# Gated cross-attention with a routed feed-forward on one core: twelve expert tiles before the routing closes, values kept in SBUF, all closing loads issued in a row, and half of the first normalisation on ScalarE

## The chip, the cores and the metric

One core of one Trainium2 chip. The metric is the device time of one execution in microseconds, median of several runs. Everything below that has a time comes from one profiled execution or from the timed runs named with it.

## What is computed

Thirty-two batches of 128 tokens, width 128. Each batch attends with 16 heads of width 8 to its own context of 128 rows of width 96, then every token goes to its two best of eight experts. Cut to what matters:

```python
def _L0_xattn_ref(query, key_value, Wq, bq, Wk, bk, Wv, bv, Wo, bo):
    q = (query @ Wq + bq); k = (key_value @ Wk + bk); v = (key_value @ Wv + bv)   # 16 heads of 8
    attn = jnp.clip(jnp.einsum('bhqd,bhkd->bhqk', q, k) * scale, -CLAMP, CLAMP)
    x = jnp.einsum('bhqk,bhkd->bqhd', jax.nn.softmax(attn, axis=-1), v)
    return x @ Wo + bo
def _L0_ffn_ref(x, Wg, W1, b1, W2, b2):
    P = softmax(x @ Wg); the two largest of eight are kept and made to sum to one (P_norm)
    h = jax.nn.gelu(jnp.einsum('bsd,edf->ebsf', x, W1) + b1, approximate=False)   # F = 512
    y_e = jnp.einsum('ebsf,efd->ebsd', h, W2) + b2
    return jnp.einsum('ebsd,bse->bsd', y_e, P_norm)
x = x + jnp.tanh(g_xattn[0]) * _L0_xattn_ref(_layernorm(x), ctx_768, ...)
x = x + jnp.tanh(g_ffn[0]) * _L0_ffn_ref(_layernorm(x), ...)
```

## The kernel before

The program is written by hand, engine by engine: each engine has one list of instructions in a fixed order, and semaphores make one engine wait for another. Nothing is reordered, so an instruction that waits holds everything behind it on its engine. There are four stages.

**Projection** (`project_*`). Eight groups of four batches go through a software pipeline: the helper `pipeline` takes a list of (lag, stage), and at step t runs every stage on group t minus its lag, in the order of the list. For a group, VectorE takes the statistics (`stats`), GpSimd the inverse deviation (`rstd`), VectorE normalises the four batches (`norm`, L343), TensorE transposes them (`x_t`, L442), ScalarE copies the transposes out, TensorE multiplies by the weights (`context_products` for keys and values, `queries`), and the float32 queries and keys are cut into three bfloat16 parts by ScalarE, VectorE and GpSimd in turn. TensorE also runs `find_nan` (L456) at lag 3, after the products of its step; ScalarE's `key_value` (L488) waits for the count of `find_nan` of the group two before. SP stores parts and values to DRAM and loads them back in the layout of the attention: `load_key_stack` and `load_query_stack` bring in one pair of batches each (two batches, four SBUF buffers, `QKB`). The four buffers are cleared first, by VectorE (one pair) and GpSimd (three pairs), `clear_queries` L251 and `clear_keys` L247.

**Attention** (`attend_*`). One loop over the step t, a batch per step, with other work of earlier and later batches in the same step. Scores for the row maxima run three steps ahead (`AHEAD`); the maxima go to DRAM and back into the query stack (`move_maxima`, L739 and L742), then the shifted scores, the exponentials (`exps`, L953), the clamps on GpSimd (L1214) and on VectorE (`clamp_low`, L1005), and the product with the values (`values`, L821). Values are loaded from DRAM by pair (`load_v`). After a batch's output projection the residual is formed, and once a group of tokens is ready (four batches; the last two groups have two) it is routed in the same loop: variance, `rstd` on GpSimd (L1209), `shift` on VectorE (L1024), the second normalisation on ScalarE (`x2_norm`), transposes, logits, ranks, positions. Constants `U_RSTD` to `U_SCAT` say how many steps after the last batch of a group each of these runs. GpSimd writes each token's row twice into a queue in DRAM, one region per expert (`scatter_rows`, L1186).

**Experts.** When every token has its place, VectorE computes a table (`make_table`, L1242 to L1265): for each of 39 tiles of 256 rows its expert and its first row. SP and ScalarE pad the ends of the eight regions (`pad_ends`, L1271). Then, per tile: SP loads rows (`rows`, L1320) and weights (`weights`, L1327 and L1328, four buffers), TensorE transposes (L1352), multiplies (`first` L1364), ScalarE applies gelu (L1401), TensorE multiplies again (`second` L1380), VectorE adds the bias and multiplies by the row's weight, GpSimd scatters the answers (L1456). SP's `weights(t)` waits until the second product of tile t-4 is done.

**Closing.** SP loads the two answers of every token, eight groups, two buffers (`answers_sync`, L1475), VectorE adds both to the residual, and ScalarE's queue stores (L1484). SP's load of a group waits until VectorE is done with the group two before.

## Time and profile before

| | us |
|---|---|
| median of 3 runs | 516.05 |
| lowest, highest | 514.45, 520.89 |
| profiled execution | 516.83 |
| its span, first to last instruction | 514.80 |
| mean granted TensorE clock, share of full speed | 0.863 |

The profiled execution is 2.03 us longer than its span, and 0.78 us over the median.

### The profile page before, as it was taken

The page shows a single profiled execution, that of the slowest core. Times are in us where ns is not written, and L with a number is a line of the kernel's source. Part 1 is how long each engine was busy: PE and PEld are TensorE (multiplying, and loading weights), DVE is VectorE, ACT ScalarE, POOL GpSimd, SP SyncE. Part 2 cuts the span into 40 slices and gives each one's busy share as a digit, 9 for nine tenths or more (in the row PEclk, how much of TensorE's full clock was granted, in tenths as well). Part 3 has the DMA queues.
Part 4 walks back from the last instruction along what each step waited for, and adds up shares of the span by engine and source line. Part 5 has one row for each costly group of instructions (what it writes and reads, how often), then busy time and mean ns, then how long its engine had stood idle before and what let it go on. Part 6 is the DMA issues. An engine that isn't in the chain of part 4 may idle for free.

```text
span 514.8 us, 11390 instructions
## 1 busy us (share of the span) xinstructions
PE 375.0 (73%) x3729; PEld 311.3 (60%) x3731; DVE 293.1 (57%) x860; ACT 222.2 (43%) x421; POOL 269.7 (52%) x363
## 2 busy tenths in 40 slices
PE   1778645488878787879786750299999999999200
PEld 0545413376657676758674630199999999999200
DVE  6899746266877787877783455124344343434144
ACT  2453420265757575665665521054434343444000
POOL 9585531135356777775767557125454545455400
PEclk9987875599998999997998755599999999999755
DMA  5557887134444456635311004667777777774276
GB/s 150 163 158 215 256 252 200 26 98 110 130 108 127 133 156 177 185 107 152 94 44 33 17 26 138 162 179 202 215 213 224 208 212 217 207 225 132 88 226 208
DMA packets 84735, 79.48 MB, mean 154 GB/s; under 512 B 14850, under 2 KB 71910, under 8 KB 82374
## 3 DMA queue, kind: packets, MB, share of 16 engines
q1 hardware_dynamic: 71384, 51.74, 36.3%
q10 hardware_dynamic: 8750, 17.57, 11.9%
q0 software_dynamic: 4544, 9.45, 5.5%
q8 instruction: 31, 0.51, 0.4%
q14 instruction: 26, 0.21, 0.1%
HBM read 55.99 MB, written 22.74 MB: 153 GB/s over the span
## 4 chain that ended last, share of the span: by engine, by line
PE 46%; DVE 13%; POOL 13%; DMA 9%; issue 8%; ACT 6%; SPq 2%; ACTq 1%; POOLq 0%; DVEq 0%
PE bank L1380 14%; PE sc L1364 13%; PE bank L821 4%; POOL queue_rows L1186 4%; ACT zE L953 4%; DMA zE<-answer_rows 3%; PE sc L788 3%; DVE mx L993 3%; DVE xn L343 3%; PE sc L775 2%; DMA row_maxima<-mrow 2%; POOL zE L1214 2%; PE bank L1352 2%; POOL rs L1209 2%; POOL rs L390 1%
## 5 line engine op out<-in xcount | busy, mean ns | idle before, releaser
L1456 POOL DMA_INDIRECT answer_rows<-kst,dest x78 | 74.7, 957 | 85.5 <-issue 65.8
L1401 ACT ACTIVATE kst<-sc,bias 128x256 f32<-128x256 f32 x156 | 63.2, 470 | 100.9 <-PE sc L1364 100.5
L1186 POOL DMA_INDIRECT queue_rows<-stage,idx x64 | 64.4, 1006 | 26.0 <-issue 26.0
L1380 PEld LDWEIGHTS bank<-kst 128*128 128x128 f32 x624 | 75.7, 192 | 1.9
L1380 PE MATMUL bank<-kst 128*128 128x128 f32 x624 | 75.8, 275 | 0.0
L953 ACT ACTIVATE zE<-sc,lift,alive 128x1024 f32<-128x1024 f32 x64 | 73.5, 1199 | 4.9 <-PE sc L788 4.9
L1364 PE MATMUL sc<-qst,kst 128*128 128x256 f32 x312 | 75.6, 386 | 0.0
L993 DVE TENSOR_REDUCE mx<-sc 128x8 f32<-128x1024 f32 x64 | 75.1, 1215 | 0.0
L1214 POOL TENSOR_SCALAR zE<-zE 128x1024 f32<-128x1024 f32 x64 | 55.0, 863 | 31.9 <-ACT zE L953 30.5
L1364 PEld LDWEIGHTS sc<-qst,kst 128*128 128x128 f32 x312 | 57.5, 195 | 6.3
L788 PE MATMUL sc<-qst,kst 128*128 128x128 bf16 x512 | 42.2, 239 | 17.0 <-DMA qst<-row_maxima 11.7
L1414 DVE COPY qst<-bank 128x256 f32<-128x256 f32 x39 | 16.6, 425 | 66.6 <-PE bank L1352 66.6
L775 PE MATMUL sc<-kst,qst 96*128 96x128 bf16 x512 | 43.3, 236 | 11.5 <-ACT zE L953 8.9
L788 PEld LDWEIGHTS sc<-qst,kst 128*128 128x128 bf16 x512 | 33.4, 107 | 28.0 <-issue 15.9
L821 PE MATMUL bank<-zE,vst 128*9 128x128 f32 x1024 | 37.4, 291 | 14.8 <-DVE zE L1005 14.7
L775 PEld LDWEIGHTS sc<-kst,qst 96*128 96x128 bf16 x512 | 34.5, 105 | 19.9 <-issue 18.3
L821 PEld LDWEIGHTS bank<-zE,vst 128*9 128x9 f32 x1024 | 26.8, 95 | 18.8 <-issue 17.6
L945 ACT ACTIVATE oS<-bank 128x512 f32<-128x512 f32 x32 | 19.0, 593 | 30.5 <-PE bank L821 30.5
L1352 PE MATMUL bank<-ident,qst 128*128 128x128 f32 x78 | 15.6, 284 | 19.2 <-DMA qst<-queue_rows 18.6
L1199 POOL TENSOR_TENSOR mm<-mm 128x16 f32<-128x16 f32 x32 | 7.5, 236 | 40.0 <-DVE mm L1000 39.8
L1431 DVE TENSOR_TENSOR qst<-bank,out_bias 128x256 f32<-128x256 f32 x39 | 16.6, 424 | 19.9 <-issue 14.4
L1044 DVE SCALAR_TENSOR_TENSOR x_res<-bank,tg,x_res 128x128 f32<-128x128 f32 x32 | 11.2, 350 | 28.6 <-PE bank L830 28.2
(160 smaller groups left out, 583.3 us busy)
## 6 DMA issues: line engine op xcount, KB each, us to landing
kst<-in_L_ffn_W SPq DMA_DIRECT2D x78, 256.0 KB, 3.1
qst<-q_parts ACTq DMA_DIRECT2D x12, 576.0 KB
kst<-k_parts ACTq DMA_DIRECT2D x36, 192.0 KB
qst<-queue_rows SPq DMA_DIRECT2D x39, 132.0 KB, 2.7
zE<-answer_rows SPq DMA_DIRECT2D x16, 256.0 KB, 3.8
k_parts<-parts SPq DMA_DIRECT2D x16, 192.0 KB, 2.6
q_parts<-parts SPq DMA_DIRECT2D x16, 192.0 KB, 3.5
v_ones<-vp SPq DMA_DIRECT2D x8, 288.0 KB, 2.9
```

What stands on the lines that cost most here:

```text
L775: i = pe.matmul(sc[n][:, h * S:(h + 1) * S], q[0:K_SCORES, n * H // 2 + h, cols], k[0:K_SCORES, n * H // 2 + h, cols], start=True, stop=True)
L788: i = pe.matmul(sc[n][:, h * S:(h + 1) * S], k[:, n * H // 2 + h, cols], q[:, n * H // 2 + h, cols], start=True, stop=True)
L821: i = pe.matmul(pv_ps[strip:strip + VW, c * S:(c + 1) * S], vst[b // 2 % 2][:, b % 2, h * VW:(h + 1) * VW], zE[b % 2][:, h * S:(h + 1) * S ...
L953: act.activation(zE[b % 2][:, n * 2 * BANK:(n + 1) * 2 * BANK], sc[n][:, :], ACT.Exp, bias=lift[:, 0:1], scale=alive[:, 0:1]).then_inc(s_e ...
L993: v.tensor_reduce(mx[b % 2][:, n * H // 2:(n + 1) * H // 2], sc[n][:, :].rearrange("p (h s) -> p h s", s=S), X, ALU.max).then_inc(s_sr, 1)
L1186: gp.indirect_dma_start(out=queue, out_offset=bass.IndirectOffsetOnAxis(ap=idx[g % SG][:, j, n:n + 1], axis=0), in_=stage[g % SG][:, j, n, ...
L1214: gp.tensor_scalar(z, z, E_TOP, E_LOW, ALU.min, ALU.max).then_inc(s_clampA, 1)
L1352: i = pe.transpose(xT2[:, j * P:(j + 1) * P], xt[t % TB][:, j, 0:D], ident[:, :])
L1364: i = pe.matmul(h_ps[p][f // 2][:, (f % 2) * TP:(f % 2 + 1) * TP], w1t[t % WB][:, f * P:(f + 1) * P], xT[p][:, :], start=True, stop=True)
L1380: i = pe.matmul(y_ps[p][:, j * D:(j + 1) * D], hidT[p][:, f, j * P:(j + 1) * P], w2t[t % WB][:, f, :], start=(f == 0), stop=(f == FT - 1))
L1401: i = act.activation(hidT[p][:, f, :], h_ps[p][f // 2][:, (f % 2) * TP:(f % 2 + 1) * TP], ACT.Gelu, bias=bias[t % TB][:, f:f + 1])
L1456: gp.indirect_dma_start(out=answer, out_offset=bass.IndirectOffsetOnAxis(ap=dest[k][:, j:j + 1], axis=0), in_=y[k][:, j, :], in_offset=Non ...
```

## The change

- **Routing and experts.** The stages of the routing move one step later, except statistics and `rstd`; `shift` moves from the end of a step to behind the maxima of the next; `x2_norm` runs in one step, two batches ahead of `values_copy` and two at its end. After five of the nine groups `early_table` (end of step 30) gives twelve tiles that are already full; the remaining 27 come from `final_table` (end of step 37). The tile loop is cut into steps, and from step 33 on each engine runs one step of it at the end of each attention step. Early tiles share one PSUM bank for their second product. SP pads all eight regions itself, ahead of tile 12, and the table load for gelu is no longer issued ahead.
- **Values** stay in SBUF (`v_ones`); their store and reload are gone.
- **Projection.** ScalarE normalises the last two batches of each group, as the last stage of its step; three buffers of parts instead of two (`KB`); three pairs of stacks are cleared by VectorE at the start, the fourth and the pad rows by GpSimd at step -1 of the attention; first loads come one step earlier and the fourth pair is loaded at step 0 of the attention.
- **Closing.** The answers of all eight groups have a buffer each; SP issues the sixteen loads in a row (the later four wait for the count of the group four before), and VectorE adds in place.

```diff
             def first_keys(b, k, g):
-                if b % 2 == 0 and b // 2 < 2:
+                if b % 2 == 0 and b // 2 < QKB - 1:
                     load_key_stack(sp, b // 2)
-                elif b in (4, 5):
-                    load_key_stack(sp, b - 2)
...
-            pipeline(sp, [(-2, load), (2, store_key), (1, store_value), (3, store_query),
-                          (6, store_bias), (5, first_keys), (5, first_queries)], NG, XB)
+            pipeline(sp, [(-2, load), (2, store_key), (3, store_query),
+                          (6, store_bias), (4, first_keys), (4, first_queries)], NG, XB)
...
                 if begun(b - 1):
                     v.wait_ge(s_xT, b - 1)
-                for j in range(GB):
+                    v.wait_ge(s_xn_a, b - 1)
+                v.scalar_tensor_tensor(nm1[k][:, :], mv1[k][:, :, 0], -1.0, rs1[k][:, :], ALU.mult, ALU.mult).then_inc(s_nm1, 1)
+                for j in range(GB // 2):
...
+            def norm(b, k, g):
+                if begun(b - 1):
+                    act.wait_ge(s_xT, b - 1)
+                act.wait_ge(s_nm1, b + 1)
+                for j in range(GB // 2, GB):
+                    i = act.activation(xn[k][:, j, :], x_res[:, b * GB + j, :], ACT.Identity,
+                                       bias=nm1[k][:, j:j + 1], scale=rs1[k][:, j:j + 1])
+                i.then_inc(s_xn_a, 1)
...
-            pipeline(act, [(1, x_copy), (0, context_copy), (1, key_value), (2, query)], NG, XB)
+            pipeline(act, [(1, x_copy), (0, context_copy), (1, key_value), (2, query), (0, norm)], NG, XB)
...
-            clear_queries(v, 0)
-            v.wait_ge(s_vconst, 2)
-            clear_keys(v, 0)
+            v.memset(v_ones[:, :, :, DH:VW], 1.0).then_inc(s_vconst, 1)
+            v.wait_ge(s_vconst, 3)
+            for i in range(QKB - 1):
+                clear_queries(v, i)
+                clear_keys(v, i)
...
-        U_RSTD, U_X2, U_X2T, U_LG, U_POS, U_SCAT = 2, 2, 3, 4, 5, 6
-        LAST = B - 1 + U_SCAT + GB
+        U_RSTD, U_X2, U_X2T, U_LG, U_POS, U_SCAT = 2, 3, 4, 5, 6, 7
+        LAST = B - 1 + U_SCAT
+        EARLY_G, EARLY, EARLY_AT, FIRST_TILE = 4, 12, 30, B + 2
...
+                if t == 0:
+                    load_query_stack(sp, QKB - 1)
+                    load_key_stack(sp, QKB - 1)
...
+                g = group_at(t, U_RSTD + 1)
+                if g is not None:
+                    shift(g)
                 g = group_at(t, U_LG)
...
-                g = group_at(t, U_RSTD)
-                if g is not None:
-                    shift(g)
+                if t == EARLY_AT:
+                    early_table(v)
+                if t == LAST - 1:
+                    final_table(v)
+                experts_vector(v, t - FIRST_TILE)
...
+        def late_fills_pool(gp):
+            clear_queries(gp, QKB - 1)
+            clear_keys(gp, QKB - 1)
+            gp.memset(padrow[:, :, :], 0.0).then_inc(s_fill, 1)
...
             for t in range(NT):
+                if t == 0:
+                    sp.wait_ge(s_table, 2)
+                    sp.wait_ge(s_z, halves(B - 5, 1))
+                    for i in range(SG):
+                        sp.wait_ge(s_scat[i], scattered(EARLY_G - (EARLY_G - i) % SG))
+                if t == EARLY:
+                    pad_ends(sp, range(E))
+                    sp.wait_ge(s_pad, 16 * E)
+                    sp.wait_ge(s_idle, 16)
+                    for i in range(SG):
+                        sp.wait_ge(s_scat[i], scattered(NR - 1 - (NR - 1 - i) % SG))
+                    sp.wait_ge(s_table, 4)
                 rows(t)
-                if t >= 2:
-                    weights(t)
...
+                weights(t)
...
-                if t > 1:
+                if 0 < t < EARLY:
+                    pe.wait_ge(s_ysum, t)
+                if t > EARLY + 1:
                     pe.wait_ge(s_ysum, t - 1)
...
-            def load(b, k, g):
-                if begun(b - 1):
-                    sp.wait_ge(s_final, b - 1)
+            def load(b):
+                if b >= YB:
+                    sp.wait_ge(s_y12[b % YB], 32)
```

## Rows read from the trace of the kernel before

**Rows 1.** The page's slices, forty of 12.87 us: TensorE and its clock.
```profile
PE   1778645488878787879786750299999999999200
PEclk9987875599998999997998755599999999999755
```
**Rows 2.** Timeline, TensorE: start, length, line; last values, first tile, two later tiles.
```profile
295.97 1.90 PE L821 MATMUL bank<-zE,vst 128*9 128x128 f32 x32 [1.47 <-DVE zE L1005]
...
332.47 3.62 PE L1364 MATMUL sc<-qst,kst 128*128 128x256 f32 x8
...
343.71 1.89 PE L1364 MATMUL sc<-qst,kst 128*128 128x256 f32 x8
...
470.59 1.89 PE L1364 MATMUL sc<-qst,kst 128*128 128x256 f32 x8
```
**Rows 3.** Timeline between routing and experts: table load, table's first and last chained steps, pads.
```profile
311.27 1.28 ACT L988 ACT_TABLE_LOAD   x1
...
314.18 0.19 DVE L1244 SCALAR_TENSOR_TENSOR n_e<-count,qbase 1x8 f32<-1x8 f32 x1
...
315.28 4.12 SPq L1271 DMA_DIRECT2D queue_rows<-padrow  x4
...
317.24 0.17 DVE L1265 TENSOR_SCALAR table<-rows_f 1x39 int32<-1x39 f32 x1
```
**Rows 4.** DMA issues, page's part 6: count, KB each, median us to landing.
```profile
queue_rows<-padrow SPq DMA_DIRECT2D x4, 132.0 KB, 3.9
```
**Rows 5.** Timeline, SP's closing loads: start, length from first to last issue.
```profile
485.75 20.58 SPq L1475 DMA_DIRECT2D zE<-answer_rows  x16
```
**Rows 6.** Windows, 2 us of the closing; last columns: clock, DMA share, GB/s.
```profile
500.00:502.00 2.00, 0.00 (x0) 0.00 (x0) 0.00 (x0) 0.00 (x0) 0.00 (x0) 0.50 1.04 312
```
**Rows 7.** Timeline of the projection, TensorE's transposes and checks, ScalarE's step.
```profile
39.41 1.08 PE L442 MATMUL sc<-ident,xn 128*128 128x128 f32 x4 [2.58 <-DVE xn L343]
...
46.40 0.60 ACT L488 ACTIVATE parts<-bank 128x512 bf16<-128x512 f32 x1 [4.74 <-PE sc L456]
...
47.94 0.70 ACT L504 ACTIVATE qfull<-bank,bq_s 128x512 f32<-128x512 f32 x1
...
53.46 0.63 PE L442 MATMUL sc<-ident,xn 128*128 128x128 f32 x4 [2.23 <-DVE xn L343]
...
56.54 0.59 PE L456 MATMUL sc<-parts,zeros_b 128*128 128x512 bf16 x2
...
59.45 0.88 PE L442 MATMUL sc<-ident,xn 128*128 128x128 f32 x4 [2.32 <-DVE xn L343]
```
**Rows 8.** Groups of instructions, 0 to 75 us: busy, mean ns; idle ahead.
```profile
L343 DVE TENSOR_SCALAR xn<-x_res,mv,rs 128x128 f32<-128x128 f32 x32 | 24.1, 967 | 4.3 <-POOL rs L390 4.0
```
**Rows 9.** Timeline, the clears of the stacks on GpSimd and VectorE.
```profile
3.24 4.85 POOL L247 COPY kst<-minus_col 128x2048 f32<-128x2048 f32 x1
...
5.19 1.16 DVE L247 COPY kst<-minus_col 128x2048 f32<-128x2048 f32 x1
...
11.35 1.88 POOL L247 COPY kst<-minus_col 128x2048 f32<-128x2048 f32 x1
```
**Rows 10.** Timeline around the start of the attention.
```profile
71.90 0.69 ACT L502 ACTIVATE parts<-bank,bq_s 128x512 bf16<-128x512 f32 x1 [4.78 <-DMA q_parts<-parts]
...
73.47 1.06 PE L775 MATMUL sc<-kst,qst 96*128 96x128 bf16 x8
...
100.99 1.90 PE L821 MATMUL bank<-zE,vst 128*9 128x128 f32 x32
```
**Rows 11.** The chain that ended last: start, length, what; the first row maxima.
```profile
81.89 11.81 DMA row_maxima<-mrow
```
**Rows 12.** Waits, 100 to 300 us: who for whom, total us, times, longest.
```profile
DVE nm L1024 <- POOL rs L1209: 13.6, 8, 2.0
```
**Rows 13.** Timeline, TensorE: values of two batches that follow each other.
```profile
173.35 1.06 PE L821 MATMUL bank<-zE,vst 128*9 128x128 f32 x32
...
180.26 1.06 PE L821 MATMUL bank<-zE,vst 128*9 128x128 f32 x32 [1.67 <-DVE zE L1005]
```

More of the change, by code:

```diff
@@ L193, in build @@
         rs1 = [sb(f"rs1_{i}", [P, GB]) for i in range(XB)]
+        nm1 = [sb(f"nm1_{i}", [P, GB]) for i in range(XB)]
         xn = [sb(f"xn{i}", [P, GB, D]) for i in range(XB)]
@@ L198, in build @@
         rest = [[sb(f"rest{a}{i}", [P, GT]) for a in range(2)] for i in range(XB)]
-        parts = [[sb(f"parts{a}{i}", [P, NP3, GT], BF16) for a in range(2)] for i in range(XB)]
-        vp = [sb(f"vp{i}", [P, GB, H, VW]) for i in range(XB)]
+        parts = [[sb(f"parts{a}{i}", [P, NP3, GT], BF16) for a in range(2)] for i in range(KB)]
+        v_ones = sb("v_ones", [P, B, H, VW])
         nan_sum = sb("nan_sum", [P, 1])
@@ L239, in build @@
         s_nan = sem("s_nan")
-        q_out = [sem(f"q_out{i}") for i in range(XB)]
-        k_out = [sem(f"k_out{i}") for i in range(XB)]
-        v_out = [sem(f"v_out{i}") for i in range(XB)]
+        q_out = [sem(f"q_out{i}") for i in range(KB)]
+        k_out = [sem(f"k_out{i}") for i in range(KB)]
         s_alive = sem("s_alive")
@@ L585, in constants_tensor @@
             pe.wait_ge(s_load, SMALL)
-        vst = [sb(f"vst{i}", [P, 2, H * VW]) for i in range(2)]
         mx = [sb(f"mx{i}", [P, H]) for i in range(2)]
@@ L630, in build @@
         t_end = sb("t_end", [1, E])
+        early_count = sb("early_count", [1, E])
+        taken_end = sb("taken_end", [1, E + 1])
+        taken = sb("taken", [1, E + 1])
+        step = sb("step", [1, E])
+        left = sb("left", [1, E])
+        first_row = sb("first_row", [1, 1])
         ones_e = sb("ones_e", [1, E])
@@ L970, in attend_scalar @@
                     normalised_copy(t - 2)
-                g = group_at(t, U_X2 + 1)
+                g = group_at(t, U_X2)
                 if g is not None:
-                    for j in range(GB // 2, SIZE[g]):
+                    for j in range(min(GB // 2, SIZE[g])):
                         x2_norm(g, j)
@@ L984, in attend_scalar @@
                 if g is not None:
-                    for j in range(min(GB // 2, SIZE[g])):
+                    for j in range(GB // 2, SIZE[g]):
                         x2_norm(g, j)
-            act.wait_ge(s_pex, NR)
-            act.activation(gelu_ready[:, :], eps[:, 0:1], ACT.Gelu)
+                if t >= FIRST_TILE and t - FIRST_TILE < NT:
+                    experts_scalar(act, t - FIRST_TILE)
         def attend_vector(v):
@@ L1214, in clamp_low @@
                 gp.tensor_scalar(z, z, E_TOP, E_LOW, ALU.min, ALU.max).then_inc(s_clampA, 1)
-            for t in range(-AHEAD, LAST + 1):
+            for t in range(-AHEAD, LAST + GB):
                 g = group_at(t, U_RSTD + 1)
@@ new lines, in early_table @@
+            v.wait_ge(s_t, 12)
+            v.tensor_scalar(table[:, 0, 0:n], exp_f[:, 0:n], E - 1.0, None, ALU.min).then_inc(s_table, 1)
+            v.wait_ge(s_t, 14)
+            v.scalar_tensor_tensor(rows_f[:, 0:n], iota_t[:, 0:n], float(TP), moved_by[:, 0:n], ALU.mult, ALU.add).then_inc(s_t, 1)
+            v.tensor_tensor(step[:, :], taken[:, 1:E + 1], taken[:, 0:E], ALU.subtract).then_inc(s_t, 1)
+            v.wait_ge(s_t, 15)
+            v.tensor_scalar(table[:, 1, 0:n], rows_f[:, 0:n], float(QROWS - TP), None, ALU.min).then_inc(s_table, 1)
@@ L1379, in second, with experts_scalar @@
                     for f in range(FT):
-                        i = pe.matmul(y_ps[p][:, j * D:(j + 1) * D], hidT[p][:, f, j * P:(j + 1) * P], w2t[t % WB][:, f, :],
+                        i = pe.matmul(y_ps(t)[:, j * D:(j + 1) * D], hidT[p][:, f, j * P:(j + 1) * P], w2t[t % WB][:, f, :],
                                       start=(f == 0), stop=(f == FT - 1))
                 i.then_inc(s_y, 1)
-            for t in range(-1, NT + 1):
-                if t + 1 < NT:
-                    rows_t(t + 1)
-                if 0 <= t < NT:
-                    first(t)
-                if 0 <= t - 1 < NT:
-                    second(t - 1)
-        def experts_scalar(act):
+            if 0 <= t + 1 < NT:
+                rows_t(t + 1)
+            if 0 <= t < NT:
+                first(t)
+            if 0 <= t - 1 < NT:
+                second(t - 1)
+        def experts_scalar(act, t):
             def gelu(t):
@@ L1404, in gelu, with experts_vector @@
                         i.then_inc(s_gelu, 1)
-            for t in range(NT):
-                gelu(t)
-        def experts_vector(v):
+            gelu(t)
+        def experts_vector(v, t):
             def x_copy(t):
@@ L1506, in _ @@
                 attend_sync(sp)
-                pad_ends(sp, range(0, E // 2))
                 experts_sync(sp)
@@ L1515, in _ @@
                 attend_tensor(pe)
-                experts_tensor(pe)
+                for t in range(LAST, FIRST_TILE + NT + 1):
+                    experts_tensor(pe, t - FIRST_TILE)
             @block.scalar
@@ L1523, in _ @@
                 attend_scalar(act)
-                pad_ends(act, range(E // 2, E))
-                experts_scalar(act)
+                for t in range(LAST, FIRST_TILE + NT):
+                    experts_scalar(act, t - FIRST_TILE)
                 answers_scalar(act)
@@ L1533, in _ @@
                 attend_vector(v)
-                make_table(v)
-                experts_vector(v)
+                for t in range(LAST, FIRST_TILE + NT + 2):
+                    experts_vector(v, t - FIRST_TILE)
                 answers_vector(v)
```

229 lines of the change are left out of this document (117 added, 112 removed).

## The prediction

> **What bounds the kernel now.** I read the page's slices first: counted from 0, TensorE is always busy in slices 26 to 36, less so in the projection and the attention, and does nothing in slice 24 and in the last two [rows 1]. So there are four stages with four limits, and no share of the whole span says what a change is worth. The tile stage is TensorE's own: first products of tiles stand (470.59 - 343.71) / 34 = 3.73 us apart [rows 2], 145.5 us for 39 tiles. Nothing in the change makes a tile cheaper; what can be gained there is a start under cover of the routing. Between the last values at 295.97 and the first tile at 332.47 lie 36.5 us [rows 2]. Next I looked at the timeline of the closing, where DMA alone works, at the projection, where I followed who waits for whom round one group, at the chain of waits around the first row maxima, and at the list of waits in the attention.
>
> **The sum's base.** The profiled execution: 516.83 us, which is its span of 514.80 and 2.03 around it; it lies 0.8 above the median.
>
> **Projection and start of the attention.** Removed: half of VectorE's normalisation, 32 instructions of 967 ns now [rows 8], and GpSimd's clears beside it. Transposes of the last groups come (59.45 - 39.41) / 3 = 6.7 us apart [rows 7]. But ScalarE's new `norm` stands last in its step, and so makes a ring that was not there. TensorE's `x_t` of a group now waits for that `norm`; ScalarE's `norm` stands behind its `key_value` and `query`; `key_value` waits for `find_nan`, which TensorE runs at the end of the step that `x_t` of the group before begins. Once round, at the full clock: `x_t` to the end of `find_nan`, 53.46 to 57.13, 3.67 us; ScalarE from `key_value` to its last query pass, 46.40 to 48.64, 2.24 us; two normalisations of 128 columns, taken as 0.5 (below the 0.70 of one 512-column pass); hand-overs 0.15: 6.55 us [rows 7]. With TensorE at half its clock the first part is 39.41 to 46.40, 6.99 us, and the ring 9.9 [rows 7]. TensorE idles some 2.3 us in each round, as it does now: after 2.58 us of idling the group ran at half, after 2.23 at full, after 2.32 it changed within the group [rows 7]. I take the mean of half-speed groups at about a third, 7.65 us. VectorE's six clears of 1.16 us [rows 9] replace one pair there and a slow share with GpSimd; they put the first group some 1 us later. The last `x_t` so comes about 4 us later than 59.45. Against it stands ScalarE's wait of 4.78 us for the store of the parts [rows 10], which the third buffer takes away. First scores: unchanged at about 73.5 [rows 10].
>
> Then the gain. The first store of row maxima took 11.81 us to land [rows 11], because pairs two and three of queries and keys (1.15 MB each) and 0.29 MB of values had been issued before it. Pair three and the values are no longer ahead of it. Bounds: 11.81 again, or 2.4 like a small transfer alone (an estimate); with half of the bytes gone and the rest issued earlier I take 4, a gain of 8. The cover has an edge: GpSimd clears the fourth pair and the pad rows before its first clamps. Two passes of 1.88 us [rows 9] and some 2 for the pad rows start about 10 us after the first scores and end near 90 us; the first clamps would be due at about 91. If the passes take 4.85 [rows 9], the attention starts 5 us later. The 4.85 was measured beside VectorE's own clears, the 1.88 beside other work. The Trainium skill ("SBUF — State Buffer", Who interferes with whom) says that a VectorE copy in a two-port mode blocks GpSimd entirely and that a reduction never does; that agrees with 4.85 beside copies, and beside the maxima it would leave 1.88, by the other row the sum would be 5 us worse. Term: **-8** (from -13.5, the ring at 6.55, to +3, the ring at 9.9).
>
> **Attention steps.** VectorE waits eight times, 13.6 us in all, for GpSimd's inverse deviation before `shift` [rows 12]; the step that holds it takes 6.91 us between values, 1.67 of which TensorE spends waiting for the clamp behind that `shift` [rows 13]. With `shift` behind the next maxima that wait goes. What is late next is ScalarE: its first two `x2_norm` now stand ahead of `values_copy` and need the `shift` that runs behind two reductions. Bounds: nothing, as ScalarE waits for the values there anyway, or the same 1.7 us; I take 0.7 for each of eight groups. `early_table` adds a run of small dependent operations like today's, 3.2 us from 314.18 to 317.41 [rows 3], to VectorE's step 30, with `clamp_low` and the next values behind it; that step has no maxima, so I count 1.0. Moving values to SBUF takes a load per two batches off SP; no wait for it stands in this stage, so I count it at nothing. Term: -13.6 + 5.6 + 1.0 = **-7** (from -13 to 0).
>
> **The gap.** Counted from the last values V = 295.97. Now tile 0 starts at V + 36.5, its first product runs at half the clock (3.62 against 1.89) [rows 2], and tile 12 starts at V + 36.5 + 1.7 + 12 x 3.73 = V + 83. After: from V to the table, 18.2 us [rows 2, 3], lie four and a half steps of routing, about 4 us each. Tile 0 comes two and a half steps after V: V + 10.5. Steps 34 to 37 hold one tile each and the routing of the last two groups, in turn on every engine: ScalarE's switch between exponential and gelu (1.28 us a load [rows 3], two more than now), `final_table` on VectorE ahead of the next tile's copy, `x2_copy` behind a gelu. A step costs between 3.73 (all routing hidden) and 7.7 (none); I take 6.3, as each engine's routing stands in front of a tile's work. Tile 4 then starts at V + 36 (V + 25 to V + 41), tile 12 at V + 66, a gain of 17.
>
> The seam takes most of that back. SP comes to `pad_ends` only after `weights(11)`, which waits for the second product of tile 7. Tile 12's transposes are run ahead of tile 11's products, so TensorE needs those rows two tiles, 7.5 us, later. In that time SP must issue tile 11's weights (1 us), eight pads at 1.2 us (four took 4.12 [rows 3]; today the other four go out on ScalarE's queue beside them), 9.4 us, see them land, 3.9 [rows 4], and load the rows, 132 KB again, some 3: 17.3 us. TensorE stands for 9.8 us, and starts again at half clock, 1.7 as above. Bounds: 5 (faster issues and landings) to 14. Term: -17 + 11.5 = **-5.5** (from -17 to +4).
>
> **Closing.** From 485.75 [rows 5] to the end 29.05 us. Sixteen loads and eight stores of 256 KB are 6.29 MB, 217 GB/s on average, while the best stretches move 312 with all DMA engines busy [rows 6]. Issued in a row, 20.2 us at that rate, some 2 for the first landing and 1.3 for the last sum and store: 23.5. Term: **-5.5** (from -1, if the stores still come last, to -7.5).
>
> Sum: 516.83 - 8 - 7 - 5.5 - 5.5 = 490.8; against the median 0.8 less: **490**.
>
> **The rivals.**
> *The ring runs at half clock.* Every round starts after some 2.3 us of idling; if each falls to 1.2 GHz, the projection term is +3 instead of -8: 501. For it speaks that two of three groups in rows 7 were caught, against it that those were in another order of work. The Trainium skill ("TensorE: Matmul & The Clock Gate", HAM oscillation) describes such a loop, in which a wait in every pass makes every pass start cold; by that rule the time would be this 501, and the trace agrees in part, with granted clocks of 0.7 to 0.8 in slices 2 to 5 [rows 1].
> *The seam is hidden.* SP's pads overlap tiles 8 to 11 after all: another 11 us, 479.
> *No more than the closing and a bit.* The change doesn't start tiles early in effect: steps 34 to 37 cost the full 7.7, the seam 14, and the ring is slow: -5.5 for the closing, -7 for the attention, +3 and +2: 509.
> *Slower.* The early tiles share one PSUM bank, and VectorE and ScalarE put routing between their products; if that leaves gaps in which TensorE's clock falls to half and stays there, each such tile costs 3.73 more. With all twelve, 45 us: 535. It decides from seven tiles on (26 / 3.73). Against it: the first tile today was slow for one product only [rows 2].
>
> **How the numbers follow.** Forecast 0.57; ring at half clock 0.16; seam hidden 0.12; only the closing and a bit 0.09; slow tiles 0.06. The range leaves out the last two: 474 (the hidden seam with a ring at full clock, -5) to 506. A measurement of this kernel tells 2%, 10.3 us, from no change: faster 0.85, same 0.09, slower 0.06.
>
> **What would show it.** In the profile after: `x_t` rows about 7.6 apart and waiting for ScalarE; the first row maxima landing in about 4 us; no wait of `shift` on GpSimd; tile products from about 12 us after the last values, with a hole of some 10 us ahead of tile 12's transposes while SP issues eight pads; the closing in 23 to 24 us. I am wrong if the hole is missing, if the projection ends more than 5 us off, or if early tiles run at 7 us throughout.

## The result and the profile after

| | before | after |
|---|---|---|
| median (lowest, highest) | 515.25 (512.57, 520.89), 4 runs | 495.73 (488.51, 501.95), 4 runs |
| ratio after to before, 95% interval | | 0.954 (0.942 to 0.966) |
| profiled execution, span | 516.83, 514.80 | 501.95, 500.0 |

The change made the kernel faster by 4.6%. The ratios here and below leave out runs that were over 1.5% above the fastest of their kernel; with all runs the two medians stand at 0.962. 495.7 lies 5.7 us above the forecast of 490 and inside its range. The profiled execution after is the slowest of its four, so a second profile of the unaltered change stands beside it below (502.40 us, the slowest of its four too, span 500.4). I cut all three spans at the same instructions: the first product with the values (100.99 before), the last such product (295.97 before), the end of the last tile product, the end.

| us | before | after | after, second profile | forecast for the difference |
|---|---|---|---|---|
| start to first values | 101.0 | 100.3 | 98.7 | -8 |
| first to last values | 195.0 | 196.0 | 197.7 | -7 |
| last values to end of last product | 183.6 | 176.6 | 176.6 | -5.5 |
| end of last product to end | 35.2 | 27.1 | 27.4 | -5.5 |

So the time came from the last two stages, and a little more of it than forecast. Of the 15 us forecast for the first two, these executions show almost nothing. First the page of after, busy tenths of TensorE and its granted clock in 40 slices:

```profile
PE   1867575786897979897989678689589999999800
PEclk9987877597999999889988875979979999999965
```

Beside [rows 1]: slice 24, empty before, holds early tiles. The hole that is left is the 5 in slice 28. The end is still DMA alone.

The projection, timeline of TensorE, three transposes of successive groups, and from the list of TensorE's waits (total, times, longest) the one that ends them:

```profile
44.52 1.08 PE L427 MATMUL sc<-ident,xn 128*128 128x128 f32 x4 [2.79 <-ACT xn L466]
53.03 0.63 PE L427 MATMUL sc<-ident,xn 128*128 128x128 f32 x4 [2.79 <-ACT xn L466]
61.60 1.09 PE L427 MATMUL sc<-ident,xn 128*128 128x128 f32 x4 [2.79 <-ACT xn L466]
```

```profile
PE sc L427 <- ACT xn L466: 17.9, 8, 3.2
```

All eight groups now wait for ScalarE's normalisation, where VectorE ended the wait before [rows 7]. These three groups come 8.5 us apart. 2.79 us of idling ended once at half the clock (1.08 for the transposes), once at full (0.63) and again at half.

The start of the attention, chain of work, the DMAs in it:

```profile
88.14 4.53 DMA row_maxima<-mrow
...
102.03 8.08 DMA row_maxima<-mrow
110.13 6.28 DMA qst<-row_maxima
```

The first store of maxima takes 4.53 instead of 11.81 [rows 11]. But the fourth batch's takes 8.08, and its load 6.28: four issues of the fourth pair stand between them on SP, and values of the fourth batch come 11.0 us behind the third's, 5.8 more than the same step took in the kernel before (2.3 more in the second profile). This counts in the second row of the table.

The attention, from the lists of ScalarE's waits, before (first line) and after:

```profile
ACT stage L930 <- DVE nm L1024: 22.8, 9, 2.9
ACT stage L918 <- DVE nm L1012: 16.2, 9, 2.1
```

VectorE's wait for GpSimd's deviation ahead of `shift` was 13.6 us [rows 12] and is nearly gone. ScalarE waited for `shift` before too, and longer, but behind the exponentials of its step; now it waits 16.2 us with the copy of the values and the exponentials behind it.

The gap, timeline of TensorE:

```profile
296.29 1.06 PE L808 MATMUL bank<-zE,v_ones 128*9 128x128 f32 x32
...
305.53 3.62 PE L1412 MATMUL sc<-qst,kst 128*128 128x256 f32 x8
...
327.33 3.78 PE L1431 MATMUL bank<-kst 128*128 128x128 f32 x16 [5.06 <-DVE qst L1480]
...
331.25 1.89 PE L1412 MATMUL sc<-qst,kst 128*128 128x256 f32 x8
...
364.64 0.69 PE L1400 MATMUL bank<-ident,qst 128*128 128x128 f32 x2 [7.33 <-DMA qst<-queue_rows]
365.12 3.62 PE L1412 MATMUL sc<-qst,kst 128*128 128x256 f32 x8
```

With V = 296.29 the first tile starts at V + 9.2 and the fifth at V + 35. At 364.64 is the hole ahead of tile 12's transposes, 7.33 us; tile 11's first product behind it runs at half the clock, and tile 12's comes at V + 74.3. The pads under it, timeline of SP:

```profile
351.65 8.56 SPq L1306 DMA_DIRECT2D queue_rows<-padrow  x8
362.48 0.40 SPq L1366 DMA_DIRECT2D qst<-queue_rows  x1
```

The closing, busy time in two windows (the clock, DMA share and GB/s stand last):

```profile
480.00:490.00 10.00, 0.00 (x0) 0.00 (x0) 5.74 (x9) 0.00 (x0) 0.00 (x0) 0.50 0.96 316
490.00:500.00 10.00, 0.00 (x0) 0.00 (x0) 5.34 (x8) 0.00 (x0) 0.00 (x0) 0.50 0.95 314
```

### The profile page after: what moved, and what is told of

Same layout as the page of the kernel before. It is cut to its first block, busy times and chain, and to the rows that moved or that the text cites. A ratio compares the mean times of both kernels' runs of the same rounds, so it can differ in the third digit from the quotient of the medians.

```text
span 500.0 us, 11342 instructions
## 1 busy us (share of the span) xinstructions
PE 385.9 (77%) x3729; PEld 316.7 (63%) x3731; DVE 289.3 (58%) x877; ACT 230.9 (46%) x438; POOL 260.9 (52%) x358
## 4 chain that ended last, share of the span: by engine, by line
PE 54%; DVE 16%; ACT 10%; DMA 8%; issue 5%; SPq 3%; ACTq 1%; POOL 1%; DVEq 0%; POOLq 0%
PE bank L1431 14%; PE sc L1412 13%; DVE mx L981 6%; PE bank L808 4%; ACT zE L941 4%; PE sc L776 4%; DMA row_maxima<-mrow 3%; PE sc L763 3%; DMA kst<-answer_rows 2%; PE bank L413 2%; PE sc L417 2%; PE bank L1400 2%; PE bank L435 2%; PE bank L828 2%; PE sc L427 1%
## 5 line engine op out<-in xcount | busy, mean ns | idle before, releaser
L1431 PEld LDWEIGHTS bank<-kst 128*128 128x128 f32 x624 | 77.2, 196 | 9.7 <-DVE qst L1480 7.6
L1431 PE MATMUL bank<-kst 128*128 128x128 f32 x624 | 77.8, 279 | 6.8 <-DVE qst L1480 6.8
L1412 PE MATMUL sc<-qst,kst 128*128 128x256 f32 x312 | 77.6, 394 | 0.0
L941 ACT ACTIVATE zE<-sc,lift,alive 128x1024 f32<-128x1024 f32 x64 | 73.5, 1198 | 8.8 <-PE sc L776 8.7
L1209 POOL TENSOR_SCALAR zE<-zE 128x1024 f32<-128x1024 f32 x64 | 56.8, 891 | 29.6 <-ACT zE L941 28.4
L1412 PEld LDWEIGHTS sc<-qst,kst 128*128 128x128 f32 x312 | 58.9, 199 | 6.9
L763 PE MATMUL sc<-kst,qst 96*128 96x128 bf16 x512 | 44.7, 240 | 18.1 <-ACT zE L941 12.3
L808 PE MATMUL bank<-zE,v_ones 128*9 128x128 f32 x1024 | 39.2, 301 | 4.3 <-DVE zE L993 3.7
L933 ACT ACTIVATE qfull<-bank 128x512 f32<-128x512 f32 x32 | 18.9, 591 | 32.3 <-PE bank L808 31.2
L808 PEld LDWEIGHTS bank<-zE,v_ones 128*9 128x9 f32 x1024 | 27.1, 98 | 9.6 <-issue 6.5
L1480 DVE TENSOR_TENSOR qst<-bank,out_bias 128x256 f32<-128x256 f32 x39 | 16.6, 425 | 19.5 <-issue 14.0
L1194 POOL TENSOR_TENSOR mm<-mm 128x16 f32<-128x16 f32 x32 | 7.7, 240 | 35.5 <-DVE mm L988 35.2
L903 ACT ACTIVATE mrow<-bank 48x128 bf16<-48x128 f32 x32 | 8.6, 270 | 35.9 <-PE bank L791 35.8
```

The costliest lines, as they stand in the source:

```text
L763: i = pe.matmul(sc[n][:, h * S:(h + 1) * S], q[0:K_SCORES, n * H // 2 + h, cols], k[0:K_SCORES, n * H // 2 + h, cols], start=True, stop=True)
L808: i = pe.matmul(pv_ps[strip:strip + VW, c * S:(c + 1) * S], v_ones[:, b, h, :], zE[b % 2][:, h * S:(h + 1) * S], start=True, stop=True, ti ...
L933: act.activation(oS[:, :], pv_ps[:, :], ACT.Copy).then_inc(s_oS, 1)
L941: act.activation(zE[b % 2][:, n * 2 * BANK:(n + 1) * 2 * BANK], sc[n][:, :], ACT.Exp, bias=lift[:, 0:1], scale=alive[:, 0:1]).then_inc(s_e ...
L1209: gp.tensor_scalar(z, z, E_TOP, E_LOW, ALU.min, ALU.max).then_inc(s_clampA, 1)
L1412: i = pe.matmul(h_ps[p][f // 2][:, (f % 2) * TP:(f % 2 + 1) * TP], w1t[t % WB][:, f * P:(f + 1) * P], xT[p][:, :], start=True, stop=True)
```

## The experiments

Each ratio compares a run with runs of the kernel before on the same chip. Runs on different chips are set against each other by these ratios or by rows, as chips differ by a few us.

**The change again.** Measured: 497.83 us (495.64 to 502.40), ratio 0.963 (0.956 to 0.970).

> The changed kernel, unaltered, so that every other run has a profile and times of the same chip beside it. Forecast of all theories: 488 to 502 us; transposes of successive groups in the projection 8 to 10 us apart, about 7 us of TensorE waiting for rows ahead of tile 12, some 21 us of closing.

As expected: 8.5 us between groups, a hole of 7.41 us, 21.2 us from the first closing load to the end.

**All four batches on VectorE.**

```diff
-                for j in range(GB // 2):
+                for j in range(GB):
...
-            pipeline(act, [..., (2, query), (0, norm)], NG, XB)
+            pipeline(act, [..., (2, query)], NG, XB)
```

> VectorE normalises all four batches of a group again; ScalarE's normalisation and the waits for it are gone, everything else of the change stays. Theory (the new ring through ScalarE sets the pace of the projection): transposes of successive groups go from 8.5 back to about 6.5 us apart, the last of them comes near 58 instead of 70, and the time falls by 8 to 12 us against the unaltered change, to about 484. Rival A (VectorE is the bound once ScalarE helps less: two more normalisations of 0.97 and no others): the pace stays at 8 and the time is the same or 1 to 2 us longer. Rival B (the clock, not the order, sets the pace: groups run at half clock whatever waits): the pace stays above 8 and the time the same.

Measured: 485.91 us (479.49 to 493.07), ratio 0.933 (0.923 to 0.943), about 12 us below the unaltered change. The last transposes come at 54.3 instead of 68.6. The kernel is faster with the whole normalisation on VectorE than with half of it on ScalarE at the end of its step. The run changes ScalarE's share together with the ring; the next keeps the share.

**ScalarE's normalisation first in its step.**

```diff
-            [(1, x_copy), (0, context_copy), (1, key_value), (2, query), (0, norm)]
+            [(1, x_copy), (0, context_copy), (0, norm), (1, key_value), (2, query)]
```

> ScalarE keeps its half of the normalisation but does it ahead of the copies of keys, values and queries in its step, instead of behind them. Theory (the ring is made by the place of this stage in ScalarE's order): the ring becomes transposes, copy of the transposes, normalisation, about 3 us, which binds nothing; transposes come 5.5 to 6.7 us apart, the last near 56, and the time falls by 8 to 14 us. Rival (it is the share of the work, not its place; or the clock): the pace stays above 8 us and the time within 2 us of the unaltered change.

Measured: 484.97 us (482.88 to 486.77), ratio 0.940 (0.932 to 0.947). It is the place of the stage in ScalarE's order. Timeline of TensorE:

```profile
47.34 0.63 PE L427 MATMUL sc<-ident,xn 128*128 128x128 f32 x4 [1.46 <-DVE xn L339]
...
53.30 0.63 PE L427 MATMUL sc<-ident,xn 128*128 128x128 f32 x4 [2.30 <-DVE xn L339]
```

These two groups come 6.0 us apart, and VectorE ends the wait again, as in [rows 7]. The last values come at 278.9 instead of 296.4: everything behind the projection moved up. Beside the run above (485.91) there is no difference that the times tell: handing half of the normalisation to ScalarE brought nothing measurable here, even at the better place.

**The fourth pair one step later.**

```diff
-                if t == 0:
+                if t == 1:
                     load_query_stack(sp, QKB - 1)
```

> The load of the fourth pair of queries and keys is issued one step later, at step 1 of the attention behind the fourth batch's maxima. Theory (the fourth batch's row maxima came 8.08 and 6.28 us late because these 1.15 MB had been issued ahead of them): the step between values of the third and fourth batch falls from 11.0 to about 6 us and the time by 3 to 5 us, unless the fifth batch's maxima take over the same delay, which have two steps of slack and should hide most of it. Rival (the maxima are slow at the start for another reason, or the delay only moves on): values of batch 4 come where they came, within 1 us, and the time is the same.

Measured: 503.04 us (493.97 to 509.46), no faster. The long step is not gone, it is 13.2 us and one batch earlier. Chain of work, and timeline of TensorE:

```profile
100.69 11.61 DMA kst<-k_parts
```

```profile
112.35 1.89 PE L763 MATMUL sc<-kst,qst 96*128 96x128 bf16 x16 [7.43 <-DMA kst<-k_parts]
114.81 1.90 PE L808 MATMUL bank<-zE,v_ones 128*9 128x128 f32 x32
```

The maxima come in time, but now the pair itself is late: scores run three steps ahead, so batch 6 needs it at step 3, and TensorE waits for it in order. My theory that only the maxima were in its way fell; the bytes have to land somewhere between two deadlines. The order of issues alone does not make the long step either: with the normalisation first the same issues stand ahead of the fourth batch's maxima, their store takes 6.78 us instead of 8.08, and the step takes 5.1. What made the difference stays open.

**Pads between the tiles.**

```diff
+        PADS = {7: [0, 1], 8: [2, 3], 9: [4, 5], 10: [6], 11: [7]}
...
             def weights(t):
+                if t in PADS:
+                    pad_ends(sp, PADS[t])
                 if t >= WB:
...
-                    pad_ends(sp, range(E))
```

> SP issues the eight pads two by two and one by one, ahead of its waits for the weight buffers of tiles 7 to 11, instead of all eight behind the weights of tile 11. Theory (TensorE's hole ahead of tile 12 is SP's eight pads, their landing and the load of the rows in a row): the hole of about 7.5 us goes, first products of tiles 11 to 13 come 3.7 to 4.5 us apart, and the time falls by 8 to 9 us against the unaltered change. Rival A (the hole waits for the last scattered rows or the final table, not for the pads): it stays at about 7 us and the time is the same. Rival B (pads between the tiles hold back the weights): the hole goes, but tiles 7 to 11 come more than 4.5 us apart and the time falls by less than 4 us.

Measured: 496.40 us (486.28 to 503.02), ratio 0.949 (0.936 to 0.963); the medians can't tell it from the unaltered change. The rows can: the hole is gone, and smaller waits stand in its place. From the last values to the last product it is 171.9 us instead of 176.6. Timeline of TensorE, and of SP:

```profile
355.18 0.44 PE L1403 MATMUL bank<-ident,qst 128*128 128x128 f32 x2 [1.70 <-DMA qst<-queue_rows]
```

```profile
348.49 1.54 SPq L1306 DMA_DIRECT2D queue_rows<-padrow  x2
350.22 0.37 SPq L1377 DMA_DIRECT2D kst<-in_L_ffn_W  x1
```

With two pads, a tile takes SP 5.1 to 5.8 us; with one, 3.9. So rival B holds in part: two pads per tile are more than SP has room for.

**Closing loads two groups ahead.**

```diff
             def load(b):
+                if b >= 2:
+                    sp.wait_ge(s_final, b - 1)
```

> SP's load of the answers of a group waits again until VectorE is done with the group two before; each group keeps its own buffer, VectorE adds in place. Theory (the closing's gain is the loads in a row, which keep the DMA engines full): the closing goes from about 21 back to 28 or 29 us and the time rises by 7 to 8 us. Rival (the gain is from in-place sums and stores that need no buffer): the closing stays below 24 us and the time rises by less than 3 us.

Measured: 509.92 us (504.59 to 513.86), ratio 0.982 (0.970 to 0.993). Timeline of SP and two windows:

```profile
479.37 21.21 SPq L1524 DMA_DIRECT2D kst<-answer_rows  x16
```

```profile
480.00:490.00 10.00, 0.00 (x0) 0.00 (x0) 3.13 (x5) 0.00 (x0) 0.00 (x0) 0.50 0.76 236
490.00:500.00 10.00, 0.00 (x0) 0.00 (x0) 5.18 (x8) 0.00 (x0) 0.00 (x0) 0.50 0.71 204
```

The closing takes 29.5 us (479.37 to 508.9), as before the change, with 204 to 236 GB/s instead of 314 to 316. The gain is the loads in a row.

**All second normalisations at the end of the step.**

```diff
-                if g is not None:
-                    for j in range(min(GB // 2, SIZE[g])):
-                        x2_norm(g, j)
                 if 0 <= t - 1 < B:
                     values_copy(t - 1)
...
-                    for j in range(GB // 2, SIZE[g]):
+                    for j in range(SIZE[g]):
```

> All second normalisations of a group stand at the end of ScalarE's step, none ahead of the copy of the values. Theory (ScalarE waits some 1.9 us in each of eight groups for the shift that VectorE runs behind two reductions, with the copy of the values and the exponentials behind it): the step that takes 7.1 us falls to about 5.6, eight times 1.5 us, and the time falls by 8 to 12 us. Rival A (the exponentials and the maxima behind them set the step anyway): the step stays above 6.7 us and the time within 3 us. Rival B (four normalisations at the end, 2.2 us, delay the next step's copies on ScalarE): the step falls, the one behind it grows by as much, and the time is the same or up to 3 us longer.

Measured: 483.64 us (480.13 to 487.16), ratio 0.935 (0.927 to 0.943). Timeline of ScalarE and of TensorE in the step concerned:

```profile
168.32 0.60 ACT L933 ACTIVATE qfull<-bank 128x512 f32<-128x512 f32 x1 [0.83 <-PE bank L808]
168.90 1.20 ACT L941 ACTIVATE zE<-sc,lift,alive 128x1024 f32<-128x1024 f32 x1
...
171.59 1.57 ACT L918 ACTIVATE stage<-x_res,nm,rs 128x256 f32<-128x256 f32 x3
```

```profile
167.14 1.06 PE L808 MATMUL bank<-zE,v_ones 128*9 128x128 f32 x32
...
173.32 1.06 PE L808 MATMUL bank<-zE,v_ones 128*9 128x128 f32 x32 [0.94 <-POOL zE L1206]
```

The wait for `shift` is gone, and the step shown takes 6.2 us against 7.1 to 8.6 in the second profile of the change; the step behind it takes 5.9 against 6.0 to 7.5. From first to last values it is 191.3 us instead of 197.7. Two steps hide a part of the gain, as both wait for maxima behind large transfers: that of the fourth batch takes 10.5 us against 7.5, that of batch 18 (counted from 0) 10.9 against 8.6. The others are 11.7 us shorter together. The ratios differ by some 14 us, but the profiled execution also came through the projection 7 us sooner, with three of its last four rounds at 6.9 us and nothing altered there. The granted clock from 123 to 290 us is 0.92 against 0.90.

**No tile under the routing.**

```diff
-        ..., FIRST_TILE = 4, 12, 30, B + 2
+        ..., FIRST_TILE = 4, 12, 30, LAST + 1
...
-                for t in range(LAST, FIRST_TILE + NT):
+                for t in range(FIRST_TILE, FIRST_TILE + NT):
```

> The tile loop begins only behind the last step of the attention and of the routing, with the early table, the single bank and the late pads as in the change. Theory (the early tiles under the routing are what is left of the gap's gain, each step with a tile and routing costing some 6.3 us against 4 without a tile): first tile about 23 to 27 us after the last values instead of 9, tiles at 3.73 us from the start, tile 12 about 5 to 8 us later than in the unaltered change, and the time 4 to 8 us longer. Rival A (a tile among the routing gains nothing, as each engine's routing stands ahead of a tile's work): the time is the same within 3 us. Rival B (the tiles delay the routing more than they gain, clock included): the time falls by 3 us or more.

Measured: 508.64 us (504.86 to 510.54), ratio 0.987 (0.979 to 0.995). Timeline of TensorE:

```profile
318.46 3.62 PE L1412 MATMUL sc<-qst,kst 128*128 128x256 f32 x8
...
322.30 2.71 PE L1412 MATMUL sc<-qst,kst 128*128 128x256 f32 x8
```

The first tile starts at V + 22.5, and the thirteenth at V + 77.8 instead of V + 74.3: by rows, four tiles under the routing are worth 3.5 us. The medians, of two chips, differ by 11, and the mean granted clock was lower in all four runs (0.854 to 0.866 against 0.875 to 0.888). What made it lower, and whether it is the rest of those 11 us, stays open.

**Three moves together:** the normalisation first, the second normalisations behind, and all eight pads ahead of the weights of tile 7 (`PADS = {7: range(E)}`).

> The change with three moves in its order: ScalarE's normalisation ahead of the copies of keys, values and queries; all second normalisations behind the exponentials; SP's eight pads ahead of its wait for the weight buffer of tile 7, where SP idled 8.9 us. Theory (the ring, the wait for the shift and the pads are three separate stalls): about 13, 9 and 7 us below the unaltered change's 497.8, 469 us, within 464 to 475; the hole ahead of tile 12 gone with tiles at 3.73 us from tile 5 on. Rival (what one gives, another stall takes: the attention's step is held by the exponentials, the load of the fourth pair or the clock, so that the gains don't add): above 478 us.

Measured: 475.17 us (474.89 to 477.30), ratio 0.922 (0.919 to 0.926). The first two add up: last values at 270.0. The pads only took their hole along, to tile 8's rows. Timeline of SP and of TensorE:

```profile
307.43 8.39 SPq L1303 DMA_DIRECT2D queue_rows<-padrow  x8
316.31 0.37 SPq L1374 DMA_DIRECT2D kst<-in_L_ffn_W  x1
```

```profile
321.66 0.69 PE L1400 MATMUL bank<-ident,qst 128*128 128x128 f32 x2 [6.46 <-DMA qst<-queue_rows]
```

I had counted one tile wrong: SP's long idle stretch lies ahead of the weights of tile 6, not 7.

**Four moves:** the same, and the fourth pair cleared by GpSimd and loaded in the projection with the other three.

```diff
-                if b % 2 == 0 and b // 2 < QKB - 1:
-                    load_key_stack(sp, b // 2)
+                if b < QKB:
+                    load_key_stack(sp, b)
...
-                          (6, store_bias), (4, first_keys), (4, first_queries)], NG, XB)
+                          (6, store_bias), (5, first_keys), (5, first_queries)], NG, XB)
...
```

> As the three moves, and the fourth pair of stacks is cleared by GpSimd between its first inverse deviations and loaded with the other three in the projection, both halves of a pair in one step, one pair per step; the pad rows are filled there too. Theory (GpSimd's 5.6 us of fills ahead of its first clamps and the 1.15 MB issued ahead of the fourth batch's maxima delay the start of the attention): first values come 3 to 5 us sooner behind the first scores, no step of 10 us in the first five batches, and the time falls by 4 to 10 us against the three moves, to about 462. Rival (bytes moved earlier collide with the projection's loads and stores, or the fills with its inverse deviations): the transposes come later and the time is the same or up to 4 us longer.

Measured: 481.79 us (481.26 to 485.72), ratio 0.936 (0.931 to 0.941): 6.6 us slower than the three moves on the same chip. Timeline of SP:

```profile
65.62 4.60 SPq L298 DMA_DIRECT2D q_parts<-parts  x2
...
74.81 8.71 SPq L298 DMA_DIRECT2D q_parts<-parts  x4
83.57 0.48 SPq L734 DMA_DIRECT2D row_maxima<-mrow  x1
```

The last transposes come at 55.3, as with the three moves (54.9), but stores of queries that took SP 1.1 us a pair take up to 4.6 behind the loads, and the first maxima go out at 83.57 instead of 74.39 with the three moves. First values: 94.5 instead of 86.5. The rival, at another place than I had put it.

**Five moves:** the same, and `final_table` behind `experts_vector` in step 37.

```diff
-                if t == LAST - 1:
-                    final_table(v)
                 experts_vector(v, t - FIRST_TILE)
+                if t == LAST - 1:
+                    final_table(v)
```

> As the four moves, and VectorE computes the final table behind the fourth tile's copy and the answers of the second tile, instead of ahead of them. Theory (3.1 us of table stand ahead of the copy and of the sum that frees the early tiles' one bank, and TensorE waits 5 us for that): the step between first products of tiles 3 and 4 falls from 10.8 to about 8 us and the time by 2 to 3 us. Rival (the pads that need the table come later, the weights of tile 7 with them): the step falls, but tiles 5 to 8 lose as much, and the time is the same within 1 us.

Measured: 476.51 us (475.30 to 482.72), ratio 0.923 (0.919 to 0.928), 5.3 below the four moves. From tile 3 to tile 4 it is 5.9 us instead of 11.0, tile 4 to 5 grows to 5.5. The pads' hole stays.

**All moves but the early loads,** with the region ends computed ahead of the tile's copy and the pads where SP idles.

```diff
+        PADS = {6: [0, 1, 2], 7: [3], 8: [4], 9: [5], 10: [6], 11: [7]}
...
                 if t == LAST - 1:
-                    final_table(v)
+                    v.wait_ge(s_posr, NR)
+                    v.tensor_scalar(ends[:, :], count[0:1, :], float(DUMMY), None, ALU.add).then_inc(s_ends, 1)
                 experts_vector(v, t - FIRST_TILE)
+                if t == LAST - 1:
+                    final_table(v)
```

> The three moves without the early loads that came out slower: ScalarE's normalisation first, all second normalisations behind the exponentials, and the pads again elsewhere: VectorE computes the eight region ends ahead of the fourth tile's copy and the rest of the final table behind the second tile's answers; SP issues three pads ahead of its wait for the weight buffer of tile 6, where it idles 3.7 us, and one pad in each of tiles 7 to 11, where a tile with one pad took it 3.9 us. Theory (the hole follows SP's pads, and only as many of them are free in a tile as SP idles there): no hole ahead of tile 7 nor of tile 12, PE's last product some 164 us behind the last values plus or minus 2, against 175.8 with the three moves, and a time of 462 to 467 us. Rival (the hole is not SP's queue but the landing of rows and weights that run beside the scattered rows and answers): tiles 6 to 12 come 4.5 us or more apart, or a hole of 5 us stays at one of them, and the time is 470 us or more.

Measured: 461.47 us (457.64 to 463.36, six runs), ratio 0.897 (0.892 to 0.903). Timeline of SP and of TensorE:

```profile
296.58 2.70 SPq L1304 DMA_DIRECT2D queue_rows<-padrow  x3
...
303.23 0.40 SPq L1304 DMA_DIRECT2D queue_rows<-padrow  x1
```

```profile
297.11 2.05 PE L1432 MATMUL bank<-kst 128*128 128x128 f32 x16 [2.02 <-DVE qst L1481]
...
331.46 0.44 PE L1401 MATMUL bank<-ident,qst 128*128 128x128 f32 x2 [0.67 <-DMA qst<-queue_rows]
...
430.27 3.73 PE L1432 MATMUL bank<-kst 128*128 128x128 f32 x32
```

No hole is left; 0.67 us at the rows of tile 13 is the longest wait for rows. The last product ends 164.2 us behind the last values (269.8), against 176.6 in the change. This beats both kernels. One stall is still in it, chain of work:

```profile
169.41 8.49 DMA row_maxima<-mrow
...
177.91 7.49 DMA qst<-row_maxima
```

At step 16 SP issues a fill of 1.06 MB of pad rows ahead of these maxima, and values of batch 18 (counted from 0) come 10.8 us behind the batch before. To move that fill was not tried.

## Why the prediction was right, and where it was wrong

**Projection and start of the attention, forecast -8, measured -0.7 and -2.3.** The ring is there, and two runs show that it costs about 12 us. The mean round was nearly right, though by another mix: 7.65 us forecast, 7.98 and 7.77 measured over seven rounds. The round at full clock is 6.9 us, not 6.55 (ScalarE's two normalisations take 0.89, I had taken 0.5); the slow round is mostly 8.5, not 9.9, as the clock changes within it (granted 0.80 over such a round). I took a third of the rounds as slow; in both profiles the last four of seven took 8.5 us or more, one of them 10.2. The step that failed is the next one, "about 4 us later". That is some three rounds at 7.65 instead of 6.7, and 1 for the first group; but all seven rounds go through the ring. Timeline of TensorE, the first group before, and the last group and the first scores after:

```profile
14.14 1.12 PE L442 MATMUL sc<-ident,xn 128*128 128x128 f32 x4 [1.15 <-DVE xn L343]
```

```profile
70.12 0.63 PE L427 MATMUL sc<-ident,xn 128*128 128x128 f32 x4 [3.23 <-ACT xn L466]
...
80.83 0.61 PE L763 MATMUL sc<-kst,qst 96*128 96x128 bf16 x8 [1.81 <-DVE expert_bias L374]
```

Before, a round took (59.45 - 14.14) / 7 = 6.47 us, so seven at 7.65 are 8.2 us more by the forecast's own figure. The last transposes came 10.7 us later than before, and 9.2 in the second profile. The third buffer gave back 3.3 us of the 4.78 (from the last transposes to the first scores it is 10.7 us instead of 14.0), so "first scores unchanged at about 73.5" failed: 80.8, and 79.3 in the second profile. That is the rival of the ring at half the clock, in part. A profiled execution with the same projection came through at 6.9 us in three of its last four rounds (the second normalisations at the end of the step), so executions fall on either side; how much of the spread from 488 to 502 that is, no profile of the faster executions shows. The Trainium skill ("TensorE: Matmul & The Clock Gate", HAM oscillation) says that a wait in each pass makes each pass start cold; the trace agrees in part, as the same 2.79 us led to 1.08 and to 0.63 for the same transposes.

The gain of 8 us behind the first scores was right: from there to the first values it is 19.5 us in both profiles, 27.5 before. The first store of maxima took 4.53 (4 forecast), and GpSimd's clears 1.89 each (1.88). Timeline of GpSimd, and of VectorE beside it:

```profile
92.22 1.89 POOL L253 COPY qst<-zero_col 128x2048 f32<-128x2048 f32 x1
94.06 1.89 POOL L249 COPY kst<-minus_col 128x2048 f32<-128x2048 f32 x1
95.89 1.86 POOL L1311 MEMSET padrow<- 128x2112 f32 x1
```

```profile
94.06 3.72 DVE L988 TENSOR_SCALAR mm<-mx 128x16 f32<-128x16 f32 x1
```

The Trainium skill ("SBUF — State Buffer", Who interferes with whom) has it that a reduction never blocks GpSimd; the trace agrees for the first clear, which ran beside the reductions of the maxima. Beside the second clear and the fill of the pad rows stood a small VectorE instruction that otherwise takes 0.17 us; it took 3.72 and ended with the fill. So these fills were not free for VectorE, which the forecast left out; the first clamps came at 98.43, right behind them. Left out, too, was the next store: "pair three is no longer ahead" held for the first batches alone.

**Attention steps, forecast -7, measured +1.0 and +2.7.** The mechanism forecast, `x2_norm` late behind the `shift`, is the main cause, as the run with the second normalisations at the end of the step shows; the term was mis-sized. I took 0.7 us a group out of 0 to 1.7, on the ground that ScalarE waits there anyway; it waits 16.2 us in nine groups, 1.8 each. The clock varied as well: in the second profile one such step and the one behind it ran at granted clocks of 0.84 and 0.71 and took 7.8 and 7.5 us, another pair ran at 1.00 and took 7.1 and 6.0. Of the 8.0 and 9.7 us by which the stage fell short, 5.8 and 2.3 are the long step of the fourth batch, which the term does not hold. With the normalisations behind the exponentials the stage is 3.7 us shorter than before, half of the forecast; with the three moves, where the fourth batch's step takes 5.1, it is 11.4 us shorter.

**Gap, forecast -5.5, measured -7.0.** The base was 1.7 us too late: 343.71 [rows 2] is V + 47.7, three steps of 3.73 behind the first tile, so the half-speed first product delayed nothing, and tile 12 stood at V + 81.3 before, not V + 83. After, it came at V + 74.3 where the forecast's sum gives V + 77.5. Tile 4 at V + 35 (V + 36 forecast). The mean of steps 34 to 37 was right, their shape not: three take 4.5 to 5.9, and the one with `final_table` 10.9. The hole is 7.33 us against 9.8 forecast: the eight pads took 8.56 us of issue (9.4), landed in 1.9 (3.9 forecast), and the rows in 2.1 (3). That the pads make it, the moves show: it went when they were spread, and moved with them.

**Closing, forecast -5.5, measured -8.1 and -7.9.** The windows moved 314 to 316 GB/s, as taken. The total is 20.9 us, close to the 20.2 of the bytes alone: of the 3.3 us added for the first landing and for the last sum and store, 0.7 showed.

That the median came near 490 is in part luck. The profiled executions gained 15 us, not 26: the 15 forecast for the first two stages were missing, and the last two gave 4 more than forecast. The other executions of the first result were up to 13 us faster than the profiled one and brought the median down. The 501 of the rival, which these two executions meet, is luck as well, as it rests on a gain of 7 us in the attention that they do not show.

## What to carry to other kernels

When a stage of a ring of engines gets new work, put it where its input is ready and not at the end of the step: the same 0.9 us of work cost 13 us more at the end than ahead of the copies. A prefetch has two deadlines, its own and that of the small transfers issued behind it on the queue; count each small transfer, not the first only. Issues are work of the queue's engine: spread them by what that engine idles per tile.

## What the runs showed of the hardware

A store of 12 KB of maxima landed in 1.5 us with nothing large ahead of it on SP's queue (the change, 94.02) and in 8.5 behind 1.06 MB (the last run, 169.41). Issues themselves can last: pairs of stores of 192 KB took SP 1.1 us, and 4.6 with the stacks' loads ahead of them. TensorE's clock after the same 2.79 us of idling was at either of its levels, in one execution. A VectorE instruction of 0.17 us lasted 3.72 beside GpSimd's clear and fill, and GpSimd's clear took its 1.89 us beside VectorE's reductions.
